# The second group's query, key, value and output products from high and low parts, in a new front order

## What was changed

WHOLE loses group 1, so its q, k, v and wo products are taken by parts, as those of groups 2 and 3. VectorE gets two new pieces for it, nx_split:1 (a copy and a subtraction of 128x512) and att_lo:1 (a subtraction of 128x512). The high parts of chunks 0 and 1 are made ahead of those of the fused chunks 2 and 3: on ScalarE split_hi:0 moves from behind nxT:2 to behind nxT:0, and split_hi:1 to between q:1 and k:1; on VectorE split_lo:0 moves to behind apply1:0 and split_lo:1 to behind apply1:2. peaks1:0 moves behind nx_split:1, v:0, edge_bias:1 and shares0:0, the piece masks:0 later, and the sequences of the front are changed on all four engines. The tables of the later layers and the arithmetic of groups 0, 2 and 3 stay as they were.

```diff
-WHOLE = [0, 1]
+WHOLE = [0]
...
-HI_ACT, LO_DVE = ([*range(FUSE, UP), QK, VO] + [c for c in SPLITS if c >= UP and c not in to] for to in (HI_POOL, LO_POOL))
+HI_ACT, LO_DVE = ([QK, VO, *range(FUSE, UP)] + [c for c in SPLITS if c >= UP and c not in to] for to in (HI_POOL, LO_POOL))
...
 ORDER = {
...
     "pool":
-        "root1:0 x_plus_bo:0 root1:1 x_plus_bo:1 root1:2 probs0:0 x_plus_bo:2 probs1:0 root1:3 split_hi:4 split_hi:5 "
-        "probs0:1 probs1:1 root2:0 split_hi:6 x1_plus_b2:0 probs0:2 split_hi:7 root2:1 probs1:2 split_hi:8 split_hi:9 "
-        "gate_biases:0 x1_plus_b2:1 split_hi:10 x_plus_bo:3 root2:2 probs0:3 probs1:3 split_lo:10 root_0:0 affine_0:0 "
...
+        "root1:0 x_plus_bo:0 root1:1 x_plus_bo:1 root1:2 probs0:0 probs1:0 root1:3 x_plus_bo:2 split_hi:4 split_hi:5 "
+        "split_hi:6 probs0:1 probs1:1 split_hi:7 root2:0 x1_plus_b2:0 split_hi:8 probs0:2 root2:1 probs1:2 x1_plus_b2:1 "
+        "root2:2 probs0:3 split_hi:9 probs1:3 x_plus_bo:3 x1_plus_b2:2 root_0:0 split_hi:10 root2:3 split_hi:11 "
...
     "act":
-        "nxT:0 q:0 edges:0 k:0 edges:1 nxT:1 exps0:0 q:1 k:1 exps1:0 split_hi:2 split_hi:3 nxT:2 split_hi:0 split_hi:1 "
+        "nxT:0 split_hi:0 q:0 edges:0 k:0 edges:1 nxT:1 exps0:0 q:1 split_hi:1 k:1 exps1:0 split_hi:2 split_hi:3 nxT:2 "
         "probT_act0:0 probT_act1:0 exps0:1 att:0 exps1:1 q:2 k:2 probT_act0:1 probT_act1:1 exps0:2 att:1 n2T:0 nxT:3 "
-        "exps1:2 gelu0:0 gelu1:0 gelu2:0 probT_act0:2 q:3 k:3 gelu3:0 probT_act1:2 n2T:1 att:2 gelu0:1 exps0:3 gelu1:1 "
-        "xT_out_0:0 gelu2:1 gelu3:1 q_0:0 n2T:2 exps1:3 exps_0:0 probT_act0:3 xT_out_0:1 probT_0:0 gelu0:2 probT_act1:3 "
+        "exps1:2 gelu0:0 q:3 gelu1:0 probT_act0:2 k:3 gelu2:0 gelu3:0 probT_act1:2 n2T:1 att:2 gelu0:1 gelu1:1 exps0:3 "
+        "gelu2:1 xT_out_0:0 gelu3:1 q_0:0 n2T:2 exps1:3 exps_0:0 probT_act0:3 xT_out_0:1 probT_0:0 probT_act1:3 gelu0:2 "
...
     "dve":
-        "stats1:0 apply1:0 edge_bias:0 masks:0 stats1:1 apply1:1 peaks0:0 peaks1:0 stats1:2 v:0 shares0:0 edge_bias:1 "
-        "apply1:2 stats1:3 shares1:0 split_lo:2 split_lo:3 v:1 nx_split:2 probT_dve0:0 peaks0:1 probT_dve1:0 split_lo:0 "
-        "peaks1:1 split_lo:1 shares0:1 split_lo:4 shares1:1 x1:0 probT_dve0:1 apply1:3 peaks0:2 probT_dve1:1 apply2:0 "
-        "peaks1:2 split_lo:5 n2_split:0 nx_split:3 shares0:2 v:2 x1:1 shares1:2 split_lo:6 split_lo:7 hid_split0:0 "
-        "hid_split1:0 probT_dve0:2 v:3 apply2:1 hid_split2:0 probT_dve1:2 masks:1 n2_split:1 hid_split3:0 peaks0:3 "
-        "att_lo:2 hid_split0:1 x2:0 peaks1:3 x1:2 hid_split1:1 xT_split_0:0 split_lo:8 hid_split2:1 apply2:2 "
-        "hid_split3:1 shares0:3 n2_split:2 peaks_0:0 x2:1 y_0:0 shares1:3 probT_dve0:3 shares_0:0 split_lo:9 "
...
+        "stats1:0 apply1:0 split_lo:0 edge_bias:0 stats1:1 apply1:1 peaks0:0 nx_split:1 stats1:2 v:0 edge_bias:1 "
+        "shares0:0 peaks1:0 stats1:3 apply1:2 split_lo:1 shares1:0 split_lo:2 split_lo:3 nx_split:2 probT_dve0:0 "
+        "peaks0:1 probT_dve1:0 v:1 peaks1:1 split_lo:4 shares0:1 split_lo:5 x1:0 shares1:1 probT_dve0:1 peaks0:2 "
+        "apply1:3 probT_dve1:1 apply2:0 peaks1:2 att_lo:1 n2_split:0 nx_split:3 shares0:2 x1:1 v:2 split_lo:6 v:3 "
+        "hid_split0:0 probT_dve0:2 shares1:2 masks:0 split_lo:7 hid_split1:0 apply2:1 probT_dve1:2 hid_split2:0 "
+        "n2_split:1 hid_split3:0 peaks0:3 att_lo:2 hid_split0:1 split_lo:8 x2:0 masks:1 peaks1:3 hid_split1:1 x1:2 "
+        "xT_split_0:0 apply2:2 hid_split2:1 hid_split3:1 n2_split:2 shares0:3 peaks_0:0 x2:1 y_0:0 shares1:3 "
...
     "pe":
-        "warm:0 warm:2 nx_turned:0 q:0 warm:1 k:0 warm:3 scores:0 v:0 nx_turned:1 q:1 warm:4 k:1 fuse:0 nx_turned:2 "
-        "fuse:1 v:1 probs_turned0:0 scores:1 probs_turned1:0 attend:0 q:2 wo:0 k:2 probs_turned0:1 scores:2 "
-        "probs_turned1:1 v:2 attend:1 n2_turned:0 nx_turned:3 wo:1 up0:0 q:3 k:3 probs_turned0:2 up1:0 v:3 up2:0 "
-        "down0:0 up3:0 probs_turned1:2 scores:3 n2_turned:1 down1:0 attend:2 up0:1 down2:0 down3:0 wo:2 up1:1 down0:1 "
...
+        "warm:0 warm:2 nx_turned:0 q:0 warm:1 k:0 scores:0 v:0 nx_turned:1 warm:3 q:1 warm:4 k:1 fuse:0 nx_turned:2 "
+        "fuse:1 scores:1 probs_turned0:0 v:1 probs_turned1:0 attend:0 q:2 wo:0 k:2 probs_turned0:1 scores:2 "
+        "probs_turned1:1 v:2 attend:1 n2_turned:0 nx_turned:3 wo:1 up0:0 v:3 q:3 probs_turned0:2 up1:0 k:3 up2:0 "
+        "down0:0 up3:0 probs_turned1:2 scores:3 n2_turned:1 down1:0 attend:2 up0:1 down2:0 up1:1 down3:0 up2:1 wo:2 "
...
```

## What the kernel has to compute

```python
nx = _ln(x, ln1_g, ln1_b)
q = (nx @ wq + bq)      # k and v alike, then 8 heads of 32
scores = einsum('bhqd,bhkd->bhqk', q, k) / sqrt(HD) + bias   # bias: 0.1 * adj, -inf where adj is 0
out = softmax(scores) @ v
x1 = x + (out @ wo + bo)
x = x1 + gelu(_ln(x1, ln2_g, ln2_b) @ w1 + b1) @ w2 + b2
# then two layers of masked attention with a norm (L1), one more (L2),
# and a gated update (L3) over four edge labels; all in float32
```

## The kernel as it stood

| | |
|---|---|
| time, median of 3 runs | 256.21 us (256.19 to 259.16) |
| profiled execution: time, span | 256.13 us, 254.3 us |
| TensorE (PE) busy | 238.0 us, 94% |
| weight load (PEld) busy | 221.6 us, 87% |
| VectorE (DVE) busy | 196.8 us, 77% |
| ScalarE (ACT) busy | 153.2 us, 60% |
| GpSimd (POOL) busy | 130.7 us, 51% |
| granted TensorE clock, mean of the slowest core | 0.992 |

### One profiled run, no edit

One profiled execution on the slowest core, in us unless ns is written; L12 is line 12 of the kernel. 1 busy time (PEld: TensorE's weight loads), 2 busy tenths in 40 slices (PEclk: granted clock), 3 DMA queues, 4 the chain that ended last, 5 costly groups with the idle time before them and its releaser, 6 DMA issues.

```text
span 254.3 us, 5319 instructions; the slowest of 8 cores (253.4 to 254.3 us)
## 1 busy us (share of the span) xinstructions
PE 238.0 (94%) x1968; PEld 221.6 (87%) x1968; DVE 196.8 (77%) x559; ACT 153.2 (60%) x407; POOL 130.7 (51%) x160
## 2 busy tenths in 40 slices
PE   7898978899999999999999999999999999999971
PEld 7787767699999989999999999789899998799970
DVE  1168797999998687996798767978877756797585
ACT  2258988793586797759955568473462356434420
POOL 2234637459522254690462999878855460025511
PEclk9999999999999999999999999999999999999996
DMA  5889930000050000200000700000000000000211
GB/s 128 216 259 231 325 151 0 3 0 4 0 169 0 3 0 4 82 4 0 0 3 1 250 0 0 4 0 0 3 0 0 3 0 3 0 3 3 82 41 41
DMA packets 6889, 12.81 MB, mean 50 GB/s; under 512 B 592, under 2 KB 4688, under 8 KB 6736
## 3 DMA queue, kind: packets, MB, share of 16 engines
q1 hardware_dynamic: 6864, 12.48, 16.1%
HBM read 11.43 MB, written 1.05 MB: 49 GB/s over the span
## 4 chain that ended last, share of the span: by engine, by line
PE 63%; ACT 15%; DVE 10%; POOL 8%; issue 3%; DVEq 0%; POOLq 0%; ACTq 0%
PE bank L1179 14%; PE bank L1181 13%; PE bank L1180 13%; PE bank L1173 10%; ACT prob L666 6%; PE bank L1516 4%; PE bank L1168 3%; PE bank L1286 2%; POOL X L547 2%; POOL X L549 2%; DVE hid_lo L833 1%; POOL maskT L582 1%; POOL rstd L514 1%; ACT xT_full L627 1%; ACT L688 1%
## 5 line engine op out<-in xcount | busy, mean ns | idle before, releaser
L510 POOL TENSOR_SCALAR var<-mv 128x2 f32<-128x2 f32 x16 | 3.8, 236 | 53.5 <-DVE mv L821 47.3
L538 POOL TENSOR_TENSOR prob<-prob,share_e 128x1024 f32<-128x1024 f32 x8 | 17.0, 2129 | 22.0 <-DVE share_e L933 22.0
L666 ACT ACTIVATE prob<-prob,shift_e 128x128 f32<-128x128 f32 x64 | 24.8, 393 | 0.4 <-DVE shift_e L924 0.3
L688 ACT ACTIVATE hid_lo_full<-bank,cols 128x256 f32<-128x256 f32 x32 | 13.4, 470 | 12.9 <-PE bank L1181 12.8
L735 ACT ACTIVATE X<-X,offset,rstd 128x256 f32<-128x256 f32 x28 | 15.3, 595 | 8.9 <-POOL offset L518 8.9
L817 DVE BATCH_NORM_STATS2 stats<-X 128x6 f32<-128x256 f32 x44 | 16.5, 418 | 5.0 <-DMA cols<-in_cols 4.4
L1179 PE MATMUL bank<-xT_hi,w_lo 128*128 128x256 f32 x64 | 18.8, 294 | 0.1
L1179 PE MATMUL bank<-n2T_hi,w_lo 128*128 128x256 f32 x64 | 18.7, 292 | 0.2
L1179 PE MATMUL bank<-w_hi,hid_lo 128*128 128x256 f32 x64 | 18.5, 290 | 0.0
L1181 PE MATMUL bank<-w_hi,hid_hi 128*128 128x256 f32 x64 | 18.0, 282 | 0.0
L1180 PE MATMUL bank<-w_lo,hid_hi 128*128 128x256 f32 x64 | 18.0, 281 | 0.0
(11 more groups left out here) (182 smaller groups left out, 925.9 us busy)
## 6 DMA issues: line engine op xcount, KB each, us to landing
w_lo_full<-in_w SPq DMA_DIRECT2D x11, 512.0 KB, 5.8
first_raw<-in_w SPq DMA_DIRECT2D x2, 512.0 KB, 5.5
w_hi_full<-in_w SPq DMA_DIRECT2D x2, 512.0 KB, 5.9
rows<-in_rows SPq DMA_DIRECT2D x1, 1024.0 KB, 6.0
out_rows<-X SPq DMA_DIRECT2D x3, 256.0 KB, 2.2
X<-in_x SPq DMA_DIRECT2D x2, 256.0 KB, 4.5
X<-in_x SPq DMA_DIRECT2D x1, 512.0 KB, 4.9
adj_in<-in_adjT SPq DMA_DIRECT2D x1, 512.0 KB, 4.3
```

The source lines that it names most:

```text
L538: pool.tensor_tensor(p_, p_, share.unsqueeze(2).broadcast_to([P, HEADS, P]), ALU.mult).then_inc(ev["prob"], 1)
L666: last = act.activation(p_, p_, ACT.Exp, bias=shift[:, h:h + 1], scale=-1.0, accum_out=total[:, h:h + 1])
L688: last = act.activation(hid_of(g, p)[0][:, j, :], bank[6][:, j * TOK:(j + 1) * TOK], ACT.Gelu, bias=col("b1", 2 * p + j))
```

## Expected

TensorE was taken to bound the kernel behind 60 us, the softmax chain over ScalarE and VectorE ahead of that. Sum: 256.2 - 1.2 (parts) - 1.3 (earlier copies) + 0.9 (VectorE's added work), about 254.6 us, range 252.9 to 256.6.

## Measured

The changed kernel takes 262.47 us (median of 4 runs, 261.81 to 262.97), against 256.2 us before. The kernel is 6.3 us slower by the medians, clear of noise and outside the forecast range; whether it is slower by more than 2% the interval leaves open.

What follows compares the result with a forecast made beforehand.

Steps and rivals of the forecast that it cites:

- The other side: Behind 30 us: VectorE, set back by added 1.8 us and later peaks1:0, starts exponentials late; TensorE's savings become waits, 257.5 us.
- The gain from the parts: Group 1's q, k, v, wo: each product 1.44 us by parts against 1.74 in plain fp32, saving about 1.2 us.
- The 1.1 us of latency: Between xT_full at 19.05 us and q:1: nx_split:1 adds up to 1.1 us on VectorE, partly covered by a filler.
- its tenths for the other one: att_lo:1, near another 0.69 us on VectorE, delays wo:1 by some tenths.
- The gain from the earlier high-part copies: Copies of chunks 0 and 1, 1.90 us at 30.61 us, leave the chain; 1 to 1.5 us reaches group 1's softmax.
- a gain of 1.6 us: Whole kernel: two gains of 1.2 and 1.3 us less 0.9 us taken back, from 256.2 to about 254.6 us.

## Afterwards

### Why the prediction was wrong

**The main cause.** The new sequence of GpSimd puts two subtractions of 128x1024 (the low parts of weight chunks 10 and 11) in a row at 115 us, 5.34 us of work, with an addition behind them, just when VectorE makes the parts of two activations that TensorE needs next. VectorE's three pieces took 2.75, 2.60 and 1.63 us where the kernel before took 0.69, 0.42 and 0.69 for the same pieces. TensorE waited 1.3 and 2.9 us and on seven of eight cores came back on a lower clock, down to 0.50 of full speed. With these pieces and a bias piece alone moved into a row in the kernel before, it took 261.76 us, 5.6 us more than unchanged and nearly the 6.3 us of the whole change (262.47). With them apart in the changed kernel, and the high-part copy of chunk 10 back in its old place, it took 257.79 us. With the statistics piece of the masked-attention layer (root_0:0) also back directly behind the first subtraction, it took 256.14 us, level with 256.16 before. So the places of these GpSimd pieces account for the whole 6.3 us.

**The step that failed.** The prediction summed the pieces that the change adds and takes away in the first 60 us, and took the sequences behind them for neutral. It never costed the moves in GpSimd's sequence, and so put them at nothing without a reason. They stand in a line of the new table that the shortened diff leaves out, `root_0:1 affine_0:0 gate_biases:0 split_lo:10 split_lo:11 x1_plus_b2:3`: the two subtractions side by side, where before they ran 35 us apart. The runs put the cost of these moves at 6.3 us. It also looked for VectorE's trouble in its own added work. VectorE's busy sum did not rise (196.8 us before, 195.3 after); what counted was 5.2 us in three pieces, in the stretch where TensorE waited on them.

**The other side, as it was named.** The prediction's way to a slower kernel was VectorE set back by the parts of group 1 and by the later peaks1:0, with 257.5 us. The direction was right, the mechanism was not: with group 1 back in plain fp32 and its two VectorE pieces out, the kernel still took 261.73 us, with the same 2.9 and 1.3 us waits. The exponentials behind the later peaks1:0 did not wait for it: it ended at 25.4 us, and ScalarE went from its copy of k straight into them at 26.08 us.

**The gain from the parts, forecast 1.2 us.** The size of one product was nearly right. From its start to the next matmul behind it, q:1 takes 1.48 us by parts (21.36 to 22.84) and took 1.81 us in plain fp32 (20.21 to 22.02), and k:1 takes 1.50 us (23.65 to 25.15) and took 1.73 us (22.91 to 24.64); four such products save about 1.1 us. With the stalls removed TensorE is busy for 236.2 us in all, 238.0 before. But the work saved came back as waiting: TensorE's waits from 10 to 60 us are 7.6 us in the changed kernel and were 5.7 us. Its q:1 now waits 1.50 us for VectorE's low part. The chain of waits of the changed kernel reads:

```profile
19.01 1.03 ACT xT_full L627 x2
...
20.06 0.44 DVE xT_hi L831
...
20.52 0.70 DVE xT_lo L833
...
21.36 0.36 PE bank L1179
```

Before, q:1 began at 20.21 us, straight behind xT_full. The 1.1 us of latency that the prediction named for the new low part is there in full, and so are its tenths for the other one: wo:1 begins at 50.84 us, not at 50.43. The filler warm:3 was moved ahead of q:1, but in its old place, ahead of scores:0, there is now a wait of 0.93 us.

**The gain from the earlier high-part copies, forecast 1 to 1.5 us.** It was to reach the softmax of group 1 and did not; this term of the sum was wrong as well. The two copies, 1.90 us on the chain before, did leave their place. ScalarE's timeline in the changed kernel shows what took it:

```profile
32.31 0.60 ACT L674 ACTIVATE probT<-bank 128x512 f32<-128x512 f32 x1 [1.19 <-PE bank L1286]
34.60 0.60 ACT L674 ACTIVATE probT<-bank 128x512 f32<-128x512 f32 x1 [1.69 <-PE bank L1286]
35.09 0.39 ACT L666 ACTIVATE prob<-prob,shift_e 128x128 f32<-128x128 f32 x1
```

ScalarE is idle for 1.19 and 1.69 us before the two copies of turned probabilities, as these were not turned any sooner: TensorE waited 0.7 us for the fused weights' low part ahead of the first turn, and k:1, behind the later q:1, was late too: ScalarE began to take it out at 25.35 us, not at 24.84, and the exponentials of group 0's second half followed straight behind it. The first exponential of group 1 begins at 35.09 us, against 34.74 before. Taking work off the chain only uncovered the next thing that the chain needed.

**What the front was worth in all.** Nothing that shows: the changed kernel with its stalls removed took 256.14 us (ratio 1.0009, 1.0000 to 1.0018), where the forecast had a gain of 1.6 us. No other GpSimd sequence free of stalls was tried. In the changed kernel itself VectorE's first statistics of the masked-attention layer begin at 96.51 us, against 96.72 before.

**The clock.** In the profile of the changed kernel core 3 kept the full clock behind the same wait of 2.9 us. From the end of that wait to one and the same matmul some 40 us later, core 0, at 0.50 of the clock for some us, took 1.6 us longer than core 3, and core 1, which was low for longer, 2.8 us longer. So the low clock makes 1.6 to 2.8 of the 6.3 us on the two slowest cores; the rest goes with the two waits, 4.2 us together. With one subtraction moved away the waits were 1.3 and 0.9 us, no core's clock fell, and the kernel took 258.55 us.

**Why GpSimd's old sequence does not serve either.** VectorE's masks:1 is later in the new front (76.20 us against 68.19), and a load waits for it, with weight chunk 10 behind: it was issued at 77.26 us, not at 69.24. With GpSimd's whole old sequence the changed kernel took 261.81 us: GpSimd sat 16 us on that chunk with a normalisation piece behind it, and TensorE waited 3.4 us at 87 us. The waits lead back to masks:1, though no run moved it alone: a small piece moved on one engine can change which sequence of another engine works.

### What to carry to other kernels

When a diff moves pieces in the sequences of several engines, price every move, also on engines that are only half busy: ask what runs beside the piece in its new place, and what stands behind it in the queue. Long GpSimd instructions belong where VectorE reads PSUM or where TensorE has work in hand for their length; the kernel before ran the same kind of subtraction beside a VectorE piece at 129 us (2.75 us, too) and TensorE did not wait at all. A wait of TensorE can cost more than its length, since the clock behind it may be lower and the slowest core decides.

### What the runs showed of the hardware

A VectorE subtraction of two SBUF operands, or a cast, that begins while a GpSimd instruction runs is not slowed in proportion: in these rows it ends one undisturbed length behind GpSimd's end, to within 0.15 us. In the changed kernel the second of GpSimd's subtractions begins at 117.53 us, when the first has ended, and VectorE's subtraction (0.69 us alone), begun at 115.38, ends at 118.13; GpSimd's second ends at 120.36 (117.53 + 2.83), VectorE's cast (0.42 alone), begun at 118.04, ends at 120.64. GpSimd's row there:

```profile
117.53 2.83 POOL L602 TENSOR_TENSOR w_lo<-w_lo_full,w_hi 128x1024 fp32r<-128x1024 f32 x1
```

Instructions that read one operand from PSUM were not held up. In the kernel before, VectorE ran these beside GpSimd's split_lo:10 (93.51 to 96.95 us), the first row a little ahead of it:

```profile
92.34 1.23 DVE L993 SCALAR_TENSOR_TENSOR share<-shift,inv 128x2 f32<-128x2 f32 x1
93.49 1.21 DVE L847 TENSOR_TENSOR w_lo<-w_lo_full,w_hi 128x1024 fp32r<-128x1024 f32 x1
94.63 0.68 DVE L874 TENSOR_TENSOR xT_lo<-bank,xT_hi 128x512 fp32r<-128x512 f32 x1
95.23 0.67 DVE L940 COPY probT<-bank 128x512 f32<-128x512 f32 x1
```

The two that read a bank keep their usual 0.68 us, while the tiny one with both operands in SBUF, which met the end of a GpSimd multiplication (91.65 to 93.55 us), took 1.23 us where it takes 0.16. The second row has the other order: VectorE's subtraction of 128x1024 began 0.02 us ahead of GpSimd's and kept its 1.21 us, and GpSimd's took 3.44 us, against 2.40 us (the median of five in the kernel before). The Trainium skill, SBUF — State Buffer, section "Who interferes with whom", says that a VectorE instruction with two SBUF inputs, or a copy or cast in a two-port mode, competes with a GpSimd one that reads SBUF for a shared pair of ports, and that whoever comes second is blocked for the whole instruction, while one with at most one SBUF input outside those modes is not; these rows agree.

That the lower clock behind one and the same wait fell on seven cores and spared the eighth was not expected either. In the changed kernel's profile core 3 alone stayed at 1.00 from 118 to 132 us, and cores 1, 2 and 7 were at 0.74 to 0.75 from 123 to 132 us. It is not always core 3: by the mean clock of the whole execution (0.992 or 0.993, against 0.982 to 0.987) the other three executions spared none, cores 1 and 7, and core 6. Which cores are spared, and why, these runs do not settle.
